# Mixture of experts rebuilt inside the attention block: shared weights split early, the shared expert weights-stationary over four tiles, routing in pieces

## The edit

The second block is gone: its work follows attention's in the same block, in a class Mixture, whose tiles lie over attention's in the same memory.

- The shared weights are loaded in the last batch's last quarter of head pairs and split into high (ScalarE) and low parts (VectorE) in six pieces each beside the last head pairs.
- Each transposed tile x1T that attention makes for the router is also stored to memory (SyncE), and loaded again four tiles (one group) at a time, then split.
- The shared expert works in 8 groups of four tiles. A quarter q of the hidden columns is one piece: the weights' 128 x 128 block is stationary, and the four tiles' 512 columns move. The hidden tile comes out transposed, so neither x nor the hidden tile is transposed on TensorE. Products per tile stay at 24 for gate and up and 12 for down. Groups 0 to 3 run before the experts, 4 to 7 behind them.
- The routing's chain is cut into four pieces; two stand ahead of group 0's hidden pieces, one behind the first of these and one behind the second.
- The scatters read x1 in chunks of four tiles from a buffer of their own; six experts' gate and up weights are loaded once attention's rows are made, the down weights once the positions are made, the last two experts' gate and up weights when all scatters have landed.
- The experts' 72 slots keep their steps (transpose, gate and up, transpose, down).

```diff
+ACT_SW = {(2, "end"): (("sw", 0),), (3, "end"): (("sw", 1),), (4, "end"): (("sw", 2),), (5, "end"): (("sw", 3),), (7, "mid"): (("sw", 4),),
+          (8, "end"): (("sw", 5),)}
+DVE_SW = {(3, "end"): (("sw", 0),), (4, "end"): (("sw", 1),), (5, "end"): (("sw", 2),), (6, "end"): (("sw", 3),), (8, "mid"): (("sw", 4),),
+          (9, "end"): (("sw", 5),)}
...
+    moe = Mixture(nc, a, sb, dr, sem, psum, e, out)
...
+            def x1T_store(b, t):
+                sp.wait_ge(e["x1T_copied"], 8 * b + t + 1)
+                sp.dma_start(dr["x1T"][8 * b + t], x1T[:, t % 2].rearrange("p k t -> p (k t)")).then_inc(e[f"x1T_st{t % 2}"], 16)
+
...
+                        if it == 0 and d == 3 and b + 1 == B:
+                            moe.load_shared(sp)
...
+                if b + 1 == B:
+                    moe.load_group(sp, 0)
...
+                    if t >= 2:
+                        x1T_store(b, t - 2)
...
+            moe.sync(sp)
...
+                    act.wait_ge(e[f"x1T_st{t % 2}"], 16 * (4 * b + t // 2))
...
+                    if D1 == 4 * B - 1:
+                        table = together(table, ACT_SW)
+                        steps["sw"] = lambda n: moe.w_high(act, n)
...
+                    if not more and 3 <= i < 7:
+                        moe.x_high(act, 0, i - 3)
...
+    def load_shared(self, sp):
+        a, sb, w_shared = self.a, self.sb, self.m["w_shared"]
+        sgu, sd = sb["sgu"], sb["sd"]
+        sp.wait_ge(self.at["q_made"], 16 * B)
+        sp.dma_start(sgu[:, :, 0:SMD], a["sw_gate"].rearrange("(k p) n -> p k n", p=P)).then_inc(w_shared, 16)
+        sp.dma_start(sgu[:, :, SMD:], a["sw_up"].rearrange("(k p) n -> p k n", p=P)).then_inc(w_shared, 16)
+        sp.dma_start(sd[:], a["sw_down"].rearrange("(k p) n -> p k n", p=P)).then_inc(w_shared, 16)
+
...
+    def w_high(self, act, n):
+        high, _, whole = self.w_part(n)
+        act.wait_ge(self.m["w_shared"], 48)
+        act.activation(high, whole, ACT.Copy).then_inc(self.m["w_hi"], 1)
+
+    def w_low(self, dve, n):
+        high, low, whole = self.w_part(n)
+        dve.wait_ge(self.m["w_hi"], n + 1)
+        dve.tensor_tensor(low, whole, high.bitcast(F32), ALU.subtract).then_inc(self.m["w_lo"], 1)
+
+    def load_group(self, sp, g):
+        if g:
+            sp.wait_ge(self.m["xl_made"], 4 * g)
+        else:
+            sp.wait_ge(self.at["p_made"], NF * (8 * B - 1))
+        for u in range(2):
+            sp.wait_ge(self.at[f"x1T_st{u}"], 16 * 4 * (g // 2 + 1))
+        sp.dma_start(self.sb["xg"][:], self.dr["x1T"][4 * g:4 * g + 4].rearrange("u p n -> p u n")).then_inc(self.m["xg_in"], 16)
+
...
+    def x_low(self, dve, g, u):
+        m, xT = self.m, self.xT(g)
+        dve.wait_ge(m["xh_made"], 4 * g + u + 1)
+        dve.tensor_tensor(xT[:, 1, u], self.sb["xg"][:, u], xT[:, 0, u].bitcast(F32), ALU.subtract).then_inc(m["xl_made"], 1)
+
...
+        self.load_group(sp, 1)
+        for u in range(2):
+            sp.wait_ge(at[f"x1_st{u}"], 16 * B * NT // 2)
+        for i in range(2):
+            residual(i)
+        sp.wait_ge(at["y_made"], B * NT)
+        for j in range(2):
+            scatter_load(j)
+        for x in range(NE - 2):
+            gate_up(x)
+        sp.wait_ge(m["pos_made"], 1)
+        for u in range(2):
+            sp.wait_ge(at[f"x1T_st{u}"], 16 * B * NT // 2)
+        for x in range(NE):
+            sp.dma_start(wd[:, x], a["w_down"][x].rearrange("(k p) n -> p k n", p=P)).then_inc(m["w_exp"], 16)
+        for g in range(NG // 2):
+            for i in range(4 * g, 4 * g + 4):
+                if i == HALF - 2:
+                    for u in range(2):
+                        first_load(u)
+                base_store(i)
+                residual(i + 2)
+            if g < NG // 2 - 1:
+                self.load_group(sp, g + 2)
+                for j in ((2, 3), (4, 5, 6), (7,))[g]:
+                    scatter_load(j)
+            if g == NG // 2 - 2:
+                for q in range(2):
+                    sp.wait_ge(self.scat[q], 16 * NTT)
+                for x in range(NE - 2, NE):
+                    gate_up(x)
+
...
-                def T(i, r):
-                    x = xr[:, r, :] if shared else xe[:, r % 2, :]
-                    if shared:
-                        pe.wait_ge(x_in[r], (i - r) * 4 + (16 + (4 * NS if off else 0)))
-                    else:
-                        pe.wait_ge(s_in[r % 2], (i - r) * 8 + 16)
-                    pe.wait_ge(c["xT_copied"], i + (off + 1))
-                    if shared:
-                        pe.wait_ge(c["xl_made"], i + (soff + 1))
-                    for k in range(KD):
-                        ins = pe.transpose(psA[r % 2][:, k * P:(k + 1) * P], x[:, k * P:(k + 1) * P], ident[:])
-                    ins.then_inc(c["xT_made"], 1)
...
-                    if shared:
-                        if off == 0 and isinstance(i, int) and i == 0:
-                            pe.wait_ge(e["w_lo"], KD)
-                        pe.wait_ge(c["xl_made"], i + (soff + 3))
...
-                def T2(i, r):
-                    u = r % 2
-                    if off == 0 and isinstance(i, int) and i == 0:
-                        pe.wait_ge(e["pos_made"], 1)
-                        pe.wait_ge(e["w_lo"], KD + 1)
-                    pe.wait_ge(c["g_used"], i + (off + 3))
-                    pe.wait_ge(c["h_copied"], i + (off + 1))
-                    for k in range(kh):
-                        ins = pe.transpose(psH[:, k * P:(k + 1) * P], lh[:, u, k * P:(k + 1) * P], ident[:])
-                    ins.then_inc(c["hT_made"], 1)
...
+        def leak(g, q):
+            n = 4 * g + q
+            act.wait_ge(m["gs_made"], n + 1)
+            if n < 2:
+                act.wait_ge(at["nrm_made"], 16 * B)
+            elif g == NG // 2 and q < 2:
+                act.wait_ge(c["hT_made"], SLOTS + 1 + q)
+            else:
+                act.wait_ge(m["hl_made"], n - 1)
+            act.activation(lh[:, n % 2], G[n % 2], ACT.Copy, scale=0.01).then_inc(m["ts_made"], 1)
+
+        def h_high(g, q):
+            n = 4 * g + q
+            act.wait_ge(m["h_made"], n + 1)
+            if g == 0:
+                act.wait_ge(at["pv_made"], 8 * NF * B)
+            elif g == NG // 2:
+                act.wait_ge(c["dn_made"], SLOTS + 2)
+            else:
+                act.wait_ge(m["ysh_made"], 4 * g)
+            act.activation(self.hT(g)[:, 0, q], lh[:, n % 2], ACT.Copy).then_inc(m["hh_made"], 1)
+
+        def group(g):
+            for q in range(4):
+                leak(g, q)
+                h_high(g, q)
+
...
+        def gate_up(g, q):
+            n = 4 * g + q
+            x = self.xT(g)[:].rearrange("p s u (k t) -> p s u k t", t=P)
+            if q == 0:
+                pe.wait_ge(m["xl_made"], 4 * g + 4)
+            if n == 0:
+                pe.wait_ge(m["w_lo"], KD + 2)
+            if n < 2:
+                pe.wait_ge(at["lg_used"], NT * (B - 1) + 5 + n)
+            elif g == NG // 2 and q < 2:
+                pe.wait_ge(c["g_used"], SLOTS + 1 + q)
+            else:
+                pe.wait_ge(m["h_made"], n - 1)
+            for at_, ps in ((0, G[n % 2]), (SMD, U[n % 2])):
+                for k in range(KD):
+                    for s, (x_, w_) in enumerate(PROD):
+                        ins = pe.matmul(ps.rearrange("p (u t) -> p u t", t=P), sgu[w_][:, k, at_ + q * P:at_ + (q + 1) * P], x[:, x_, :, k],
+                                        start=(k + s == 0), stop=(k == KD - 1 and s == 2))
+            ins.then_inc(m["gs_made"], 1)
+
+        def down(g, u, ks):
+            i, h = 4 * g + u, self.hT(g)
+            pe.wait_ge(m["hl_made"], 4 * g + ks[-1] + 1)
+            if ks[0] == 0:
+                if i < 2:
+                    pe.wait_ge(at["lg_used"], NT * B - 1 + i)
+                elif i == HALF:
+                    pe.wait_ge(c["h_copied"], SLOTS + 1)
+                elif i == HALF + 1:
+                    pe.wait_ge(c["yo_made"], SLOTS + 4)
                 else:
...
+                    pe.wait_ge(m["add_made"], i - 1)
+            for k in ks:
+                for s, (h_, w_) in enumerate(PROD):
+                    ins = pe.matmul(Y[i % 2], h[:, h_, k, u * P:(u + 1) * P], sd[w_][:, k], start=(k + s == 0),
+                                    stop=(k == 3 and s == 2))
+            if ks[-1] == 3:
+                ins.then_inc(m["ysh_made"], 1)
+
...
+        def down_first(g):
+            for u in range(2):
+                down(g, u, range(3))
+            for u in range(2):
+                down(g, u, range(3, 4))
+
...
+        for g in range(NG // 2):
+            for q in range(4):
+                gate_up(g, q)
+                if g == 0 and q == 1:
+                    counts()
+            down_first(g)
+            if g + 1 < NG // 2:
+                for u in range(2, 4):
+                    down(g, u, range(4))
```

(197 more changed lines are left out.)

666 lines of the change are left out of this document (310 added, 356 removed).

## The program it belongs to

```python
x = x + ln(attention(ln(x, g_norm)) @ Wout, g_out)
logits = (x @ wt.T + repeat(cond @ wg.T)) / 2
topk_w, topk_idx = top_k(softmax(logits), 2)         # 8 experts
topk_w = topk_w / topk_w.sum(-1)
gp = leaky(einsum('th,ehm->etm', x, w_gate))         # m = 256
up = einsum('th,ehm->etm', x, w_up)
y_all = einsum('etm,emh->eth', gp * up, w_down)
y = (y_all[topk_idx, t] * topk_w[..., None]).sum(1)
p = leaky(x @ sw_gate) * (x @ sw_up) @ sw_down       # shared expert, 512 wide
out = x + y + p
```

## Baseline

| what | value |
|---|---|
| median of 3 runs | 2259.43 us |
| the profiled execution: its time, its span | 2258.9 us, 2257.2 us |
| TensorE (PE) busy | 2107.2 us, 93% |
| VectorE (DVE) busy | 1351.0 us, 60% |
| ScalarE (ACT) busy | 903.0 us, 40% |
| GpSimd (POOL) busy | 155.5 us, 7% |
| DMA | 224.14 MB, mean 99 GB/s |
| mean granted clock of TensorE | 0.973 of full speed |

### Its profile

The page is one execution under the profiler, slowest core; times in us unless marked ns, Lnnn a source line. Parts: engine busy times, 40 slices in busy tenths (PEclk is TensorE's granted clock), DMA queues, the critical chain, the costliest instruction groups (busy, mean ns, idle before and its releaser), DMA issues. The chain is left out here.

```text
span 2257.2 us, 30909 instructions
## 1 busy us (share of the span) xinstructions
PE 2107.2 (93%) x10478; PEld 1446.9 (64%) x10479; DVE 1351.0 (60%) x2691; ACT 903.0 (40%) x1483; POOL 155.5 (7%) x201
## 2 busy tenths in 40 slices
PE   4679999999999999999999999939999999999998
PEld 2466666786666786666786665737864444444786
DVE  7757778757778757778767776673322222222576
ACT  3335555435555435555435555311112222222211
POOL 0000000000000000000000000024420000000354
PEclk9779999999999999999999999969999999999999
DMA  5152011133011133111123110146842222222576
GB/s 167 58 181 76 19 57 57 66 112 111 21 57 56 66 106 94 44 57 57 57 93 118 43 38 19 56 161 230 283 169 88 93 91 85 93 93 89 182 231 196
DMA packets 139071, 224.14 MB, mean 99 GB/s; under 512 B 19136, under 2 KB 68928, under 8 KB 136912
## 3 DMA queue, kind: packets, MB, share of 16 engines
q1 hardware_dynamic: 127600, 188.03, 25.8%
q0 software_dynamic: 10240, 33.56, 4.5%
q10 hardware_dynamic: 1120, 1.08, 0.1%
HBM read 142.87 MB, written 79.77 MB: 99 GB/s over the span
## 5 line engine op out<-in xcount | busy, mean ns | idle before, releaser
L788 PE MATMUL psV<-E,V 128*128 128x512 f32 (+3 forms) x1536 | 554.7, 495 | 0.0
L1133 DVE TENSOR_TENSOR E<-E,EB 128x1024 f32<-128x1024 f32 (+3 forms) x384 | 355.2, 954 | 110.9 <-ACT E L506 108.5
L506 ACT ACTIVATE E<-psS,negc 128x1024 f32<-128x1024 f32 (+1 forms) x320 | 323.6, 1022 | 193.5 <-PE psS L764 191.8
L788 PEld LDWEIGHTS psV<-E,V 128*128 128x128 f32 x1536 | 265.0, 190 | 181.4 <-issue 133.2
L1969 DVE TENSOR_TENSOR m_lh<-m_G,m_lh 128x256 f32<-128x256 f32 (+1 forms) x104 | 52.7, 507 | 359.1 <-ACT m_lh L1764 359.1
L1845 PE MATMUL m_G<-m_wgu,m_late 128*128 x576 | 259.1, 592 | 0.0
L764 PE MATMUL psS<-QT,KT 64*128 64x512 f32 (+3 forms) x2304 | 255.3, 358 | 1.1 <-ACT E L506 0.9
L764 PEld LDWEIGHTS psS<-QT,KT 64*128 64x128 f32 x2304 | 185.0, 187 | 64.3 <-issue 30.8
L1764 ACT ACTIVATE m_lh<-m_G 128x256 f32<-128x256 f32 (+1 forms) x104 | 46.7, 449 | 394.3 <-PE m_G L1845 216.5
L811 PE MATMUL psQ<-Wst,xnTh 128*128 128x256 f32 x896 | 187.9, 308 | 6.0 <-issue 5.2
L1845 PEld LDWEIGHTS m_G<-m_wgu,m_late 128*128 128x128 f32 x576 | 103.8, 190 | 103.3 <-issue 103.3
(11 more groups left out here) (310 smaller groups left out, 3433.2 us busy)
## 6 DMA issues: line engine op xcount, KB each, us to landing
EB<-bias_rows SPq DMA_DIRECT2D x32, 1024.0 KB, 6.1
sorted_rows<-zero SPq DMA_DIRECT2D x4, 4608.0 KB, 22.5
m_xq<-sorted_rows SPq DMA_DIRECT2D x72, 256.0 KB, 2.7
expert_rows<-m_yo SPq DMA_DIRECT2D x72, 256.0 KB, 2.0
Wst<-wq_parts SPq DMA_DIRECT2D x16, 1024.0 KB, 8.3
xtok<-in_x SPq DMA_DIRECT2D x8, 1024.0 KB, 9.0
xt<-in_x SPq DMA_DIRECT2D x32, 256.0 KB, 2.8
x_rows<-y SPq DMA_DIRECT2D x32, 256.0 KB, 2.0
```

The costliest lines, as they stand in the source:

```text
L506: act.activation(E[:, F % 4, :, 0:w], psS[F % 2][:, :, 0:w], ACT.Exp, bias=sb["negc"][:]).then_inc(e["exp_made"], 1)
L788: ins = pe.matmul(psV[:, h, q - 512 * c:q - 512 * c + w], V3[:, j, DH * (1 - h):DH * (3 - h)], E[:, F % 4, h, at:at + w], start=False, sto ...
L1133: ins = dve.tensor_tensor(E[:, F % 4, :, at:at + w], E[:, F % 4, :, at:at + w], EB[n % 2][:, :, q - P * j:q - P * j + w], ALU.mult)
```

## Timing with the edit

The kernel now needs 0.88% more time.

The changed kernel takes 2277.84 us, the median of 4 runs (2275.15 to 2279.12), against 2257.78 us before: a ratio of 1.0088, with a 95% interval of 1.007 to 1.0105. It is some 20 us slower. The profiled executions' spans are 2276.1 and 2257.2 us, 18.9 us apart.

A forecast was written before the change was run, and what follows sets the result against it. TensorE was taken to set the time, busy 20.00 of 20 us in the shared expert's steady stretch. The terms 17 + 12.5 + 12.5 - 8 - 6 - 2 = 26 us gave about 2233 us, between 2209 and 2250 us 8 times in 10.

The forecast's parts named there:

- The hole between attention and the shared expert: At 1480 to 1520 us, TensorE works 7.3 of 40 us; filling it with old tiles' gate-up products wins 17 us.
- Eight transposes a tile dropped: In the shared expert, dropping eight transposes saves TensorE 0.78 us a tile, 12.5 us in each half of 16 tiles.
- VectorE's order in the second half: Next group's low parts stand behind weighted sums on VectorE: 2 us for each of three groups, 6 us lost.
- Attention's extra copies, splits and stores: In attention, the added copies, splits and stores cost 2 us.
- Scatters and their neighbours in the first half: Before the experts, rereading x1, reading transposed tiles and loading two experts' weights after all scatters give back 8 us.
- The strongest way to the other side: Scatters keep their pace, experts start near 1680 us, VectorE's order eats the second half's gain: about 2267 us; slower had 0.05.
- the forecast's price of the last weights: Behind the scatters, before the experts: loading the last weights, 2.1 MB at 285 GB/s, takes 7 us.

## Review

### Why the prediction was wrong

The forecast was 2233 us, 26 us less than before; the kernel took 20 us more. The main cause of the measured outcome is the place of the next group's low parts on VectorE. (A low part is what is left of a tile of rows when its high part is taken off; the shared expert's products need both.) In the changed kernel TensorE's next gate-up pieces need four low parts. Each but the first stands behind one of VectorE's last sums, and the third of these sums waits for a residual load, the rows that it adds. In the second half TensorE stood 22.7 us at three group boundaries for that, and then ran at half its clock for a while. With the four low parts ahead of the four sums, in the second half alone, the kernel took 2255.55 us, 22.3 us less than the changed kernel's 2277.84: more than the whole 20 us by which the change made it slower. In both halves it took 2250.61 us.

- *The hole between attention and the shared expert: 17 us won, plus 12.5 us for transposes, minus 8 us.* Right in mechanism, and nearly in size up to the experts' first product, which came 170.2 us behind the router's last one and 190.5 us before: 20.3 us won, where 21.5 were forecast. In the 40 us behind attention's end TensorE works 36.5 us, 8.2 us before. By the last expert product 12.9 us were left, and 18.4 like for like: 48 shared products instead of 24 stand ahead of that product (24 more at 0.23 us, 5.5 us).
- *Eight transposes a tile dropped, 12.5 us a half.* They are gone (256 products fewer on TensorE), and the products themselves kept their spacing of 0.23 us. In the second half that time was given back as waits. Even with the low parts first the stretch from the last expert product to the end was 146.5 us, 152.9 before; 5.5 of these 6.4 us are the moved products, so hardly 1 us came through. TensorE still waited 14 us there, 9.9 us of it for sums that free a bank.
- *VectorE's order in the second half: 2 us for each of three groups, 6 us.* This is the step that failed. It named the right place, but priced the low parts as if every sum could run when its turn came. The sum waits for a residual load, of which only two are in flight; the load is issued by SyncE behind a base tile's load (a tile of the first half, kept in memory until the experts' rows are added) that waits for a store to land (4.67 us at the second boundary), and needs 5.84 us itself. That made 7 to 8 us a boundary, and about 3 us more at each, in which the products were 0.42 instead of 0.23 us apart. The stretch from the last expert product to the end grew by 18.6 us (24.1 like for like), where 6.5 us less were forecast. With each base load issued a tile later, so that it waited for an older store, the kernel took 2264.38 us, 13.5 us less.
- *Attention's extra copies, splits and stores: 2 us.* Mis-sized: attention ended 13.2 us later. Without the transposed tiles' stores (the shared expert then loads the same bytes from the untransposed rows) the kernel took 2262.71 us, 15.1 us less, and attention ended 10.4 us earlier. SyncE issues the sixth tile's store of a pass behind the eighth tile's row store, ScalarE's copy of the eighth transposed tile waits for it to land, and the router's last product waits for the copy: 9.7 us of TensorE's time in four passes.
- *Scatters and their neighbours in the first half: 8 us given back.* The place was right: the experts still start on the last scatter, but it landed 14.9 us earlier than before, and what was given back stands behind it. From that landing to the experts' first product it is 17.1 us, 9.3 before, with the last two experts' weights and a slower load of sorted rows (7.63 us, 2.86 before) in between. With low parts first in both halves instead of the second alone the time fell by 4.9 us only, and TensorE's wait for sorted rows, 12.7 us in the changed kernel, was 20.3 us. With the scatters' source chunks issued earlier on top, the last scatter landed 8.1 us earlier and the kernel took 2244.86 us.

Low parts first in both halves and no transposed stores, together, took 2240.47 us, 17 us below the kernel before and 7.5 us above the 2233 us that were forecast. The forecast had charged 8 us for these two terms and they cost 37.4, so they hold some 29 of its 45 us of error; 4.9 us of their single gains overlap, with TensorE waiting 21.0 us for sorted rows in that run. In that kernel attention ends 3.8 us later than before, the stretch to the last expert product is 16.0 us shorter (21.5 like for like, as forecast for the first half), and the one to the end 6.5 us shorter (1.0 like for like). So most of what is still missing lies in the second half; no run separates it further. The strongest way to the other side, as forecast, had scatters that kept their old end and an eaten second half; the second half was eaten, but by a wait and not by VectorE's work, and the scatters ended earlier than before.

Of the clock the Trainium skill's page "TensorE: Matmul & The Clock Gate", section "HAM oscillation — how this bites in real kernels", says that a wait for DMA between groups of products can throttle TensorE again, at the cost of a slow start for every group. By that rule, the trace agrees: the granted clock is 0.81 of full speed in 2140 to 2160 us and 0.74 in 2180 to 2200 us, and after 8.09 us without a product the products run at the lower of the two levels, 1.2 GHz, until 2147.7 us (0.42 us apart, then 0.23 us). Of the order on SyncE the Trainium skill's page "DMA: Bandwidth & Descriptors", section "Anatomy of one DMA — SWDGE (gpsimd) path", says that DMA engines do not wait on semaphores and that the issuing sequencer does, before it dispatches. The trace agrees: in the second half SyncE waited 39.4 us in 12 waits for stores of sums to land, with the residual loads behind them.

### What to carry to other kernels

Where an engine alternates between work that feeds the busiest engine and work that waits for a transfer, put all of the former first: here the price of the mixed order was set by the wait of the latter (7 to 8 us a boundary), not by its busy time. When a new order is forecast, follow each wait of an in-order engine to the transfer behind it, and that transfer to what its issuing engine waits for in its own order. Of a store added to a queue ask what is issued ahead of it and who must wait for its landing: here that made 9.7 us of waiting on the busiest engine.

### What was not expected of the hardware

A load of 256 KB of residual rows took 4.7 us to land in the median of the second half, and up to 7.67 us at a boundary, beside gathers and stores (214 GB/s in all, on average from 2105 us to the end); the stores of sorted results, 256 KB each, land in 2.0 us in the experts' stretch. Between 1500 and 1540 us the DMA engines were fully busy (share 1.04 and 1.01) at 368 and 352 GB/s, above the 285 GB/s on which the forecast's price of the last weights was worked out.
